# Depthwise convolution on TensorE in 64 by 64 blocks, and a shifted order of work around it

**Profiler page.** The page is one execution under the profiler, slowest core; times in us unless marked ns, Lnnn a source line. Parts: engine busy times, 40 slices in busy tenths (PEclk is TensorE's granted clock), DMA queues, the critical chain, the costliest instruction groups (busy, mean ns, idle before and its releaser), DMA issues. The chain is left out here.

```text
span 2573.4 us, 30669 instructions
## 1 busy us (share of the span) xinstructions
PE 2265.6 (88%) x8040; PEld 1346.9 (52%) x8040; DVE 1932.4 (75%) x3026; ACT 1680.3 (65%) x3822; POOL 1921.3 (75%) x1045
## 2 busy tenths in 40 slices
PE   5999999999999999999999999999999856259993
PEld 4555555555555555555555555555555435236662
DVE  1888888888888888888888888888888864652222
ACT  5777777777777777777777777777777724012223
POOL 1788888888888887888888888888888870027772
PEclk8999999999999999999999999999999985569997
DMA  6699998999999889989998988998989886315556
GB/s 177 109 157 162 160 162 159 161 163 159 162 160 161 161 161 165 163 160 170 164 160 161 162 162 159 160 163 161 159 159 161 158 133 211 106 29 103 103 100 157
DMA packets 294696, 390.03 MB, mean 152 GB/s; under 512 B 16864, under 2 KB 206560, under 8 KB 294560
## 3 DMA queue, kind: packets, MB, share of 16 engines
q0 software_dynamic: 215760, 257.98, 65.2%
q1 hardware_dynamic: 77280, 130.65, 15.7%
q10 hardware_dynamic: 1584, 0.54, 0.1%
HBM read 124.35 MB, written 34.08 MB: 62 GB/s over the span
## 5 line engine op out<-in xcount | busy, mean ns | idle before, releaser
L1039 POOL TENSOR_TENSOR da<-da,cb 128x1024 f32<-128x1024 f32 x512 | 1385.1, 2705 | 250.1 <-DVE first L943 202.0
L936 DVE TENSOR_TENSOR_SCAN da<-da,pv 128x512 f32<-128x512 f32 x1024 | 1193.9, 1207 | 17.7
L766 PE MATMUL pv<-mv,ut 128*128 128x512 f32 x2048 | 1013.4, 619 | 84.8 <-DVE da L936 84.8
L553 ACT ACTIVATE da<-dl,rate 128x256 f32<-128x256 f32 x2048 | 845.9, 495 | 35.8 <-PE pY L777 31.4
L766 PEld LDWEIGHTS pv<-mv,ut 128*128 128x128 f32 x2048 | 378.6, 194 | 465.7 <-issue 230.3
L930 DVE TENSOR_TENSOR pv<-pv,first 128x16 f32<-128x16 f32 x512 | 90.2, 176 | 231.8 <-PE pv L766 223.5
L660 PEld LDWEIGHTS pp<-xnT,w_in 128*128 128x128 f32 x1024 | 205.7, 201 | 95.8 <-issue 69.4
L660 PE MATMUL pp<-xnT,w_in 128*128 128x256 f32 x1024 | 253.2, 392 | 2.8 <-ACT xnT L449 2.8
L686 PE MATMUL pp<-tmp,wdiag 128*128 128x256 f32 x1024 | 239.5, 381 | 0.0
L1070 POOL DMA_DIRECT2D da<-da x128 | 214.4, 1675 | 28.8 <-DMA da<-da 26.6
L686 PEld LDWEIGHTS pp<-tmp,wdiag 128*128 128x128 f32 x1024 | 191.3, 189 | 77.0 <-issue 54.4
(11 more groups left out here) (153 smaller groups left out, 2467.6 us busy)
## 6 DMA issues: line engine op xcount, KB each, us to landing
da<-da POOLq DMA_DIRECT2D x128, 1024.0 KB, 8.4
cb<-c_rows SPq DMA_DIRECT2D x128, 512.0 KB, 6.1
da<-da POOLq DMA_DIRECT2D x128, 512.0 KB, 5.9
da<-da POOLq DMA_DIRECT2D x128, 256.0 KB, 6.9
xo<-seq SPq DMA_DIRECT2D x32, 256.0 KB, 4.7
seq<-xo SPq DMA_DIRECT2D x32, 256.0 KB, 2.2
w<-in_w SPq DMA_DIRECT2D x16, 512.0 KB, 5.5
x_in<-seq SPq DMA_DIRECT2D x31, 256.0 KB, 2.7
```

The costliest lines, as they stand in the source:

```text
L553: ins_ = act.activation(da[et][:, :, n, :], dl[q][:, et, :].rearrange("p (b t) -> p b t", b=NB), ACT.Exp, scale=rate[c // NC][:, et, n:n + 1])
L766: mm = pe.matmul(pv[u % 2][:, h * HN:(h + 1) * HN, :], ut[q][b][:, et * P:(et + 1) * P], mv[q][b][:, h * HN:(h + 1) * HN, :], start=True, ...
L936: dve.tensor_tensor_scan(a[:, to], a[:, to], v[:, to], 0.0, ALU.mult, ALU.add).then_inc(s["scan_done"], 1)
L1039: pool.tensor_tensor(h, h, cb[:, b, :], ALU.mult).then_inc(s["p_done"], 1)
```

**Old kernel.**

| | value |
|---|---|
| median of three runs | 2578.93 us |
| profiled execution | 2575.18 us, its span 2573.4 us |
| mean granted TensorE clock | 0.937 of full speed |
| PE busy | 2265.6 us (88%) |
| VectorE busy | 1932.4 us (75%) |
| GpSimd busy | 1921.3 us (75%) |
| ScalarE busy | 1680.3 us (65%) |
| convolution L686, PE | 1024 records, 239.5 us |
| step projection L716, PE | 256 records |
| v blocks L766, PE | 2048 records, 1013.4 us |
| scans L936, VectorE | 1024, 1193.9 us |

**Reference program.**

```python
xz = einsum('bld,ed->ble', rmsnorm(x), in_w); xb, z = split(xz, 2)
xc = conv_general_dilated(xb, cw, padding=[(3, 0)], feature_group_count=512)   # 4 taps, each channel alone
xb = silu(xc + cb)
delta, B, C = split(einsum('ble,re->blr', xb, xp_w))
delta = softplus(einsum('blr,er->ble', delta, dtw) + dtb)
dA = exp(delta[..., None] * -exp(a_log));  mi = delta[..., None] * B * xb[..., None]
v = 0.6 * v + mi_t;  h = dA_t * h + v;  y_t = einsum('ben,bn->be', h, C_t)      # scan over time
x = x + einsum('ble,de->bld', (y + dp * xb) * silu(z), out_w)
```

**Modification.** The convolution uses 64 by 64 diagonal blocks. The channels of the input projection are reordered on the host so that the two row halves of one tile belong to output tiles of the two different PSUM tiles. Both conv pieces stand in slot 0 of the chunk before, where conv(3) alone stood; the x part and the u blocks move later by up to one slot, and so do correction, step size, step input and the moving blocks on VectorE. On ScalarE conv_out(0) moves from the end of a chunk to the start of the next, and the last four exponentials of tile 2 stand ahead of the logarithm.

```diff
-                    act.wait_ge(s["proj_done"], job_conv(g, c, i) + 1)
+                    act.wait_ge(s["proj_done"], job_conv(g, c, 1) + 1)
...
-            items = [("front", conv_out(1)),
+            items = [("front", conv_out(0)),
+                     ("front", conv_out(1)),
...
                      ("own", exps(2, 8, 12)),
+                     ("own", exps(2, 12, N)),
                      ("front", softplus_ln),
-                     ("own", exps(2, 12, N)),
...
-                     ("front", exps(0, 10, N)),
-                     ("pre", conv_out(0))]
+                     ("front", exps(0, 10, N))]
...
-            def conv(et):
+            def conv(e):
                 def f(g, c):
-                    i, e = divmod(et, 2)
-                    slot = job_conv(0, c, i) % 2
                     if starts_layer(c):
-                        pe.wait_ge(s["diag_set"], ET * TAPS * (c // NC) + TAPS * (et + 1))
+                        pe.wait_ge(s["diag_set"], ET * TAPS * (c // NC) + 2 * TAPS * (e + 1))
                     if e == 0:
-                        ring(job_conv(g, c, i), 2 + slot)
+                        ring(job_conv(g, c, 1), 2 + job_conv(0, c, 1) % 2)
                         pe.wait_ge(s["halo_done"], g + 1)
-                        pe.wait_ge(s["proj_read"], job_x(g, c, i) + 1)
+                    pe.wait_ge(s["proj_read"], job_x(g, c, e) + 1)
+                    take_waits(pe, s["waited_pe"])
                     for k in range(TAPS):
-                        mm = pe.matmul(pp[slot][:, e, :], wdiag[:, et, k, :], xb[:, et, k:k + TC],
-                                       start=(k == 0), stop=(k == TAPS - 1))
-                    if e == 1:
-                        mm.then_inc(s["proj_done"], 1)
+                        for half in range(2):
+                            m, t = half * HP, 2 * e + half
+                            for i in range(2):
+                                r = i * HP
+                                mm = pe.matmul(pp[job_conv(0, c, i) % 2][m:m + HP, e, :],
+                                               wdiag[r:r + HP, t, k, r:r + HP], xb[r:r + HP, t, k:k + TC],
+                                               start=(k == 0), stop=(k == TAPS - 1))
+                                if e and half and k == TAPS - 1:
+                                    mm.then_inc(s["proj_done"], 1)
...
-            items = [(0, "front", conv(3)),
-                     (0, "back", n_sum(1)),
+            items = [(0, "back", n_sum(1)),
+                     (0, "front", conv(0)),
+                     (0, "front", conv(1)),
...
                      (10, "pre", x_part(0)),
-                     (11, "front", u_block(0)),
-                     (12, "front", u_block(1)),
+                     (12, "front", u_block(0)),
                      (12, "own", n_sum(0)),
-                     (13, "pre", x_part(1)),
-                     (13, "front", u_block(2)),
-                     (14, "front", u_block(3)),
-                     (14, "pre", conv(0)),
-                     (15, "pre", conv(1)),
-                     (15, "pre", conv(2))]
+                     (13, "front", u_block(1)),
+                     (14, "pre", x_part(1)),
+                     (14, "front", u_block(2)),
+                     (15, "front", u_block(3))]
...
-                     (8, "front", correction),
-                     (9, "front", step_size),
                      (9, "back", gate(3)),
-                     (10, "front", step_input),
-                     (11, "front", moving(0)),
-                     (12, "front", moving(1)),
+                     (9, "front", correction),
+                     (10, "front", step_size),
+                     (11, "front", step_input),
+                     (12, "front", moving(0)),
                      (13, "own", gate(0)),
-                     (13, "front", moving(2)),
-                     (14, "front", moving(3))]
+                     (13, "front", moving(1)),
+                     (14, "front", moving(2)),
+                     (15, "front", moving(3))]
...
+    def by_rows(w):
+        return w.reshape((NL, 2, 2, 2, HP) + w.shape[2:]).swapaxes(1, 3).swapaxes(1, 2).reshape(w.shape)
+
+    w_in = a["L0_attn_in_proj_w"]
+    w_in = np.concatenate((by_rows(w_in[:, :E]), w_in[:, E:]), axis=1)
```

More of the change, by code:

```diff
@@ L58 @@
 P_NORM = 0
+HP = P // 2
 P_CW = P_NORM + DK
@@ L580, in front @@
                     ut_copy(b)(0, 0)
-                for f in (xnT_scale, halo_front, xb_copy(0), xb_copy(1), halo_keep, conv_out(0)):
+                for f in (xnT_scale, halo_front, xb_copy(0), xb_copy(1), halo_keep):
                     f(1, 1)
-            items = [("front", conv_out(1)),
+            items = [("front", conv_out(0)),
+                     ("front", conv_out(1)),
                      ("own", exps(1, 0, N)),
@@ L802, in front @@
             def front(g, c):
-                for f in (x_transpose, x_part(0), x_part(1), conv(0), conv(1), conv(2), conv(3), x_proj, dt_proj,
+                for f in (x_transpose, x_part(0), x_part(1), conv(0), conv(1), x_proj, dt_proj,
                           b_transpose):
@@ L809, in front @@
                     u_block(b)(g, c)
-                for f in (x_transpose, x_part(0), x_part(1), conv(0), conv(1), conv(2)):
+                for f in (x_transpose, x_part(0), x_part(1)):
                     f(g + 1, 1)
-            items = [(0, "front", conv(3)),
-                     (0, "back", n_sum(1)),
+            items = [(0, "back", n_sum(1)),
+                     (0, "front", conv(0)),
+                     (0, "front", conv(1)),
                      (2, "own", z_part(0)),
@@ L1629 @@
     per_channel = [a["L0_attn_norm_w"].reshape(NL, DK, P).transpose(0, 2, 1),
-                   a["L0_attn_conv_w"].reshape(NL, ET, P, TAPS).transpose(0, 2, 1, 3).reshape(NL, P, -1)]
+                   by_rows(a["L0_attn_conv_w"]).reshape(NL, ET, P, TAPS).transpose(0, 2, 1, 3).reshape(NL, P, -1)]
     per_channel += [a["L0_attn_conv_b"].reshape(NL, ET, P).transpose(0, 2, 1), one,
@@ L1644 @@
         "x": a["L0_attn_x"][0],
-        "w_in": tiles(a["L0_attn_in_proj_w"].transpose(0, 2, 1)),
+        "w_in": tiles(w_in.transpose(0, 2, 1)),
         "w_out": tiles(a["L0_attn_out_w"].transpose(0, 2, 1)),
```

**Forecast.** TensorE was taken to set the pace, busy 61.3 us of a 65.6 us chunk. Its 2.9 us less work, minus 0.84 us on ScalarE, gave 2.1 us in 31 chunks, 65 us: 2514 us, range 2480 to 2570.

**Outcome.** New time over old: 1.036, so slower.

The changed kernel took 2672.02 us (median of four runs, 2667.03 to 2676.63) against 2579.14 us for the kernel before; the ratio is 1.036, with a 95% interval of 1.0339 to 1.0382. It is slower by 93 us, or 3.0 us in each of 31 chunks.

What follows compares the result with a forecast made beforehand.

Steps and rivals of the forecast that it cites:

- the whole convolution now stands in unit 0, behind a v block and the sum: TensorE, unit 0: convolution moved there whole, yet expected to end some 3 us earlier, giving 2.1 us a chunk.
- The cost of the blocks: TensorE convolution: 64 block records at 0.06 to 0.07 us, about 4.0 us, replacing 6.9 us: 2.9 us less a chunk.
- half the pace of the step projection: TensorE: the step projection takes 0.13 us a record; half again was estimated for 64-column blocks, 0.06 to 0.07 us.
- the way to the other side that the prediction named: Unit 0: block records at 0.13 us each, 64 taking 8.5 us, time about 2650 us; chance of slower 0.14.
- What an earlier convolution is worth: Unit 0 into ScalarE's chain: convolution ending some 3 us earlier, less 0.84 us, gives 2.1 us in each of 31 chunks.
- 0.84 us: ScalarE: conv_out(0) moves behind the whole convolution, into the chain up to the x projection; taken off the gain each chunk.
- The later steps: Later correction and u blocks: claimed only to level the load, with no term of their own in the 2.1 us.

**Why the prediction was wrong.**

**The outcome and its cause.** The prediction was 2514 us, faster by 65 us; measured were 2672.0 us, slower by 93 us. The main cause lies in unit 0, the first of the 16 units of a chunk of 256 steps. There TensorE, which works in order, now meets the sum over the states of channel tile 1 before the convolution. In the chunk that was read closely it gets there 6.6 us after the last DMA that accumulates into the sum's operands was issued, and over 30 chunks that DMA takes 8.8 to 12.1 us to land. TensorE stands still 2.3 to 6.0 us in each of them, and in 25 of the 30 the convolution then took 4.3 to 5.7 instead of 3.6 us; in the chunk read closely the granted clock had fallen from 1.00 to 0.50. With the convolution put ahead of the sum, and nothing else changed, the kernel took 2515.7 us, 156 us less, and was 2.4% faster than the kernel before.

**The step that failed.** The prediction said that "the whole convolution now stands in unit 0, behind a v block and the sum" (a v block is what TensorE makes for one unit), and that it should all the same end some 3 us earlier. It counted the sum by its duration and never asked when its operands arrive. The row that had the answer was to be had: in the kernel before, that DMA was issued at 1078.63 us and landed 12.1 us later, at 1090.7 us, while the sum began at 1091.95 us. No wait was to be seen, because 5.3 us of convolution in units 14 and 15 and 1.73 us in unit 0 came first. In this chunk, taking that work away could not bring the sum forward by more than 1.2 us; over 30 chunks the sum began 1.1 to 6.5 us after the landing, with a median of 2.3 us, against 7.0 us of work taken from ahead of it.

**What the wait cost besides its own length.** Where the wait was 3.29 us, the clock went to half, the sum took 2.00 instead of 1.06 us and the convolution 5.63 instead of 3.61 us, another 3.0 us. Over 30 chunks the standing still comes to 103 us and the slow pace of the two groups to 53 us. The prediction had no term for either. When the convolution was run once more in the time of the wait, the time fell from 2672.0 to 2626.4 us in spite of the additional work: the granted clock stayed at 1.00, and the convolution took 3.6 us from start to start again.

**The cost of the blocks: right in kind, 0.4 us too high.** The prediction estimated 4.0 us for the 64 block records, as half the pace of the step projection; at full clock they took 3.61 us, against 6.9 us for the full 128 by 128 products, so that the work saved is 3.3 and not 2.9 us. One record every 0.056 us also settles the way to the other side that the prediction named, a pace of 0.13 us a record: it isn't what happened, though it would have given 2650 us, near the time measured. With full products in the changed order the kernel took 2765.2 us, so that the blocks saved 93 us even there. The Trainium skill, TensorE: Matmul & The Clock Gate, section Part 3: Packing small matmuls — row/col tiling, states that small products at different positions of the array run concurrently, with a measured speedup of 3.07 for four row tiles. This case, with two row by two column positions, agrees that they run side by side: 64 records at the 0.215 us of a full product's record would be 13.8 us, and 3.61 us is 3.8 times less.

**What an earlier convolution is worth: the number was met, its working was not.** The prediction took 2.9 us less work, let all of it arrive, and took off 0.84 us, since half of what ScalarE does with the convolution's output now starts only after the whole of it: 2.1 us a chunk. With the convolution ahead of the sum, blocks against full products came to 1.9 to 2.0 us a chunk (2515.7 against 2578.2 us). But in both of those kernels ScalarE's work stands behind the convolution, so the 0.84 us is no part of that difference; of the 3.3 us saved, 1.3 to 1.4 us was lost elsewhere. What the traces show beside it is another wait of TensorE for a DMA, ahead of the next sum over the states: 47 us in 30 chunks with the blocks, 0.5 us with full products. The 0.84 us itself came to 0.45 us: in one chunk of each kernel, from the end of the convolution to the end of ScalarE's chain behind it, it was 12.58 us in the kernel before and 13.03 us in the one with blocks ahead of the sum. That the number agreed is in part luck. In the changed kernel none of this came into play, as the convolution ended later, not earlier.

**The later steps: right that they bring little.** The prediction said that the later correction and u blocks "only level the load". With them put back alone the kernel took 2685.8 us, no less than the changed one, and with full products ahead of the sum the new order took 2578.2 us, the same as the old order's 2580.0 us.

**Two readings.** The prediction called 65.6 us one chunk; chunks follow one another in 64.1 us. It read units 14, 15 and 0 as about 5.2 us each; that holds for the first two, and unit 0 took 4.3 us (1088.51 to 1092.81 us). Neither enters its sum.

**What stays open.** Why the DMA of the sum in unit 0, issued beside unit 13, needs 8.8 to 12.1 us wasn't isolated. In the changed kernel one issued from the same line at 1534.0 us, beside another unit, landed in 7.0 us. Beside the one at 1111.93 us stand four loads of C, issued from 1112.58 us on. The Trainium skill, Trainium Kernel Development and Optimization, section Key Constraints, states that DMAs from the queues of different engines all run on the same 16 DMA engines and interleave; that fits, but no run took these loads away. What decides whether the clock falls in such a wait is open too: in the changed kernel it fell after one of 2.27 us and stayed up after one of 3.37 us.

**What to carry to other kernels.**

Before a piece of work is put in front of another on an in-order engine, compare the time at which its last operand lands, above all of a DMA, with the time at which the engine will get there once the work ahead of it is gone; the old profile shows no wait exactly where the removed work covered it. Put the piece whose operands are there, and on which other engines wait, in front, and the one that waits for a transfer behind it. Then look at the next transfer down the line, which the faster order may now overtake in its turn. A wait of TensorE can cost its own length once more, if the clock falls with it: look at the granted clock in the stretch after the wait.

**What the runs showed of the hardware.**

- At full clock, 64 by 64 blocks of float32, four positions of the array in turn, pass at one record of 256 columns every 0.056 us. The whole convolution is 1.9 times as fast as with full products; 64 records in fours against 32 one by one would make 2.0.
- The granted clock after a standstill of 3.29 us was 0.50, after one of 2.29 us 1.00. The length alone doesn't decide: in the same run it was 0.52 after one of 2.27 us, while after one of 3.37 us sum and convolution passed in 1.06 and 3.62 us, at full pace. With full products in the changed order a wait of 3.41 us was followed by a sum of 1.13 us and a convolution of 7.08 us, both at full pace, and one of 3.47 us by 2.07 and 9.16 us.
- The kernel before has such falls too: after TensorE's wait of 2.29 us for VectorE, up to 1123.84 us, the granted clock was 0.68 over the next 3 us.
- Additional TensorE work made a kernel faster: 64 more records in each chunk, in place of a standstill, gave 46 us back.
